# First projected tile made in the attention, and a new order of work in the output projection

**Profiler page.** How to read it: one execution, slowest core, us unless ns; L and a number is a source line. 1 busy time by engine, 2 the same in 40 slices (tenths; PEclk the granted TensorE clock), 3 DMA queues, 4 the chain that set the end, 5 groups by cost and what they waited for, 6 DMA issues and landing times.

```text
span 953.1 us, 20443 instructions; the slowest of 8 cores (941.1 to 953.1 us)
## 1 busy us (share of the span) xinstructions
PE 878.5 (92%) x6124; PEld 534.5 (56%) x6124; DVE 747.5 (78%) x1331; ACT 552.7 (58%) x1140; POOL 126.9 (13%) x147
## 2 busy tenths in 40 slices
PE   2798999999999897869799899999999999999996
PEld 1343455555555443327677376585775856748543
DVE  3875558888889268884789899797997979979883
ACT  1244497788778558777677167192580934908400
POOL 3321000000000367773000000000000000000000
PEclk9998999999999899979899999999999999999999
DMA  9986699989996248799957312021040210102002
GB/s 200 255 239 195 208 251 252 267 235 254 236 260 186 74 141 243 238 233 253 248 198 207 87 45 71 1 90 26 23 92 1 90 24 23 68 1 90 1 24 109
DMA packets 66169, 136.76 MB, mean 143 GB/s; under 512 B 23822, under 2 KB 34318, under 8 KB 66064
## 3 DMA queue, kind: packets, MB, share of 16 engines
q1 hardware_dynamic: 60096, 125.92, 45.3%
q0 software_dynamic: 5968, 9.55, 6.7%
HBM read 114.12 MB, written 25.17 MB: 146 GB/s over the span
## 4 chain that ended last, share of the span: by engine, by line
PE 49%; DVE 7%; issue 4%; DMA 2%; POOL 2%; ACT 2%; DVEq 0%; ACTq 0%; POOLq 0%
PE po L1199 21%; PE pb L1139 14%; PE po L1139 7%; PE po L1162 4%; DMA x3sp<-late 2%; DVE apar L1558 2%; PE po L1116 2%; PE pb L1199 1%; POOL late L962 1%; DVE st L1409 1%; DVE st L1410 1%; DVE st L1398 1%; ACT late L1246 1%; DVE st L1399 1%; DVE B2all L1541 0%
## 5 line engine op out<-in xcount | busy, mean ns | idle before, releaser
L1199 PE MATMUL po<-B2all,late 128*128 128x512 fp8e4 x960 | 212.5, 381 | 0.0
L1139 PE MATMUL pb<-x3w,w1r 128*128 128x258 bf16 x1368 | 178.1, 276 | 0.0
L1199 PEld LDWEIGHTS po<-B2all,late 128*128 128x128 bf16 x960 | 94.3, 98 | 110.9 <-issue 2.2
L1139 PEld LDWEIGHTS pb<-x3w,w1r 128*128 128x128 fp8e4 x1368 | 134.2, 98 | 22.8 <-issue 0.2
L495 ACT ACTIVATE Ex<-pS,negC 128x384 bf16<-128x384 f32 (+1 forms) x256 | 129.3, 567 | 30.1 <-PE pS L391 30.1
L1284 ACT CAST Ab<-pb 128x258 bf16<-128x258 f32 x171 | 63.6, 379 | 67.6 <-PE pb L1139 65.1
L1139 PE MATMUL po<-x3w,w1r 128*128 128x258 bf16 x680 | 90.3, 273 | 0.0
L1162 PE MATMUL po<-Ab,diag 128*128 128x256 bf16 x408 | 68.2, 276 | 18.1 <-ACT Ab L1284 10.6
L994 POOL TENSOR_TENSOR rsq<-vae,mhalf 128x1 f32<-128x1 f32 x16 | 9.4, 589 | 493.5 <-DVE vae L1484 480.8
L1139 PEld LDWEIGHTS po<-x3w,w1r 128*128 128x128 fp8e4 x680 | 66.2, 97 | 10.7
L1116 PE MATMUL po<-wvs,mid 128*128 128x512 bf16 x256 | 66.2, 405 | 3.8 <-ACT mid L1240 3.8
(11 more groups left out here) (173 smaller groups left out, 1469.3 us busy)
## 6 DMA issues: line engine op xcount, KB each, us to landing
wst<-w1t SPq DMA_DIRECT2D x38, 512.0 KB, 8.4
mid<-w2t SPq DMA_DIRECT2D x32, 512.0 KB, 5.6
xin<-w1t SPq DMA_DIRECT2D x26, 512.0 KB, 9.5
xin<-x SPq DMA_DIRECT2D x16, 512.0 KB, 8.1
xin<-w2t SPq DMA_DIRECT2D x16, 512.0 KB, 8.9
wst<-w2t SPq DMA_DIRECT2D x16, 512.0 KB, 8.9
mid<-x SPq DMA_DIRECT2D x16, 512.0 KB, 5.5
x2sp<-late SPq DMA_DIRECT2D x16, 512.0 KB, 7.6
```

The costliest lines, as they stand in the source:

```text
L1139: ins = e.matmul(pA[n % 3][:, 0:258], w1r[:, d * DH + h * 128:d * DH + (h + 1) * 128], x3w[s % 2][:, d * XP + 15:d * XP + 273], start=(d = ...
L1199: return e.matmul(pm(sm, i, ofs), H2q[sm % 2][:, h * TS + i * 128:h * TS + (i + 1) * 128], w2r[:, h * D + ofs * 512:h * D + (ofs + 1) * 51 ...
```

**Timings so far.**

| | us |
|---|---|
| time, median of 3 (lowest to highest) | 954.82 (953.51 to 955.64) |
| the profiled execution's own time | 954.74 |
| its span on the slowest core | 953.1 |
| spans of the cores | 941.1 to 953.1 |
| busy: TensorE / VectorE / ScalarE / GpSimd | 878.5 / 747.5 / 552.7 / 126.9 |

**Reference program.**

```python
x = x + layernorm(attn(layernorm(x)))      # 16 heads, window 128, then out @ wo + bo
x = x + layernorm(ffn(layernorm(x)))
# ffn: h = bit_linear(x, w1)               # 1024 -> 4096
#      h = silu(depthwise_conv1d(h, 3 taps))
#      bit_linear(h, w2)                   # 4096 -> 1024
# bit_linear(x, w): rows of x rounded to 8 bits by their largest magnitude,
#      w rounded to -1, 0, 1 by its mean magnitude, then x @ w.T
```

**Patch.** Tiles 0 to 3 are transposed in units 118 to 121 of the attention, copied by VectorE into the no longer needed normalised input, and tile 0 is multiplied in units 122 and later. VectorE, ScalarE and GpSimd go over the tiles one at a time. All x3 rows are scaled by VectorE (`x3_row`, which is `x3_odd` for every tile). GpSimd makes one diagonal group per two tiles between its power and its addition, and the others behind the tiles, with the last four x3 stores among them. x3 stores on the load queue go out one tile earlier. Eighteen steps of the feed-forward on ScalarE stand between the last tiles. The wait for the last three x3 stores moves from chunk 16 of the first slice to the first chunk of the second, and to VectorE's first scaling of the first slice. PSUM tiles are dealt out in another turn. `marked` signals without waiting; a later function waits. The core of the diff:

```diff
+    B1all = sb(whole, "B1all", [128, NC * T], BF16)
+    po_first = ps(whole, "po_first", [128, 1024], F32)
+    ones1 = sb(whole, "ones1", [2, 128], BF16)
+    s_o1, s_otr, s_oev, s_pomm = (sem(n) for n in ("s_o1", "s_otr", "s_oev", "s_pomm"))
...
+    aT_first = [B1r3[:, :, 1536 + t * 128:1664 + t * 128] for t in range(4)]
...
-    pQ = [ps(st1, f"pQ_{i}", [128, 512], F32) for i in range(2)]
+    pQ = [po_first[:, i * 512:(i + 1) * 512] for i in range(2)]
...
+            def row_transpose(t):
+                if t == 0:
+                    e.wait_ge(s_qe, NG)
+                    e.wait_ge(s_gr, NP)
+                e.wait_ge(s_no, NU // 2 - 8 + t // 2 + 1)
+                if t >= 2:
+                    e.wait_ge(s_oev, t - 1)
+                for c in range(NC):
+                    ins = e.transpose(pQ[t % 2].bitcast(BF16)[:, c * 128:(c + 1) * 128],
+                                      B2[t][:, c * 128:(c + 1) * 128], iden[:])
+                ins.then_inc(s_otr, 1)
+
+            def first_product(m):
+                ofs, c = m // 9, m % 9
+                if m == 0:
+                    e.wait_ge(s_oev, 4)
+                    e.wait_ge(s_wo, 64)
+                    e.wait_ge(s_brow, 1)
+                    e.wait_ge(s_o1, 1)
+                if c < NC:
+                    e.matmul(pQ[ofs][:, :], aT_first[0][:, c, :],
+                             wvs[:, c * D + ofs * 512:c * D + (ofs + 1) * 512],
+                             start=(c == 0), stop=False)
+                else:
+                    ins = e.matmul(pQ[ofs][:, :], ones1[:, :], borow[:, ofs * 512:(ofs + 1) * 512],
+                                   start=False, stop=True)
+                    if ofs == 1:
+                        ins.then_inc(s_pomm, 1)
...
+                if 118 <= u < 122:
+                    row_transpose(u - 118)
+                if u >= 122:
+                    first_product(2 * (u - 122))
+                    first_product(2 * (u - 122) + 1)
...
+            def row_evac(t):
+                e.wait_ge(s_otr, t + 1)
+                e.tensor_copy(aT_first[t], pQ[t % 2].bitcast(BF16).rearrange("p (c q) -> p c q", q=128)
+                              ).then_inc(s_oev, 1)
...
+    po4 = [ps(ffnw, "po4_0", [128, 1024], F32), po_first, ps(ffnw, "po4_2", [128, 1024], F32)]
+    po = [po4[(t + 1) % 3] for t in range(NT)]
+    pA = [pb[0], pb[1], po[NT - 3][:, 0:512]]
+    pC = po[NT - 3][:, 512:1024]
+    pM = [po[t][:, k * 512:(k + 1) * 512] for t in (NT - 2, NT - 1) for k in range(2)]
...
-        e.wait_ge(s_x3a if t % 2 == 0 else s_x3d, t // 2 + 1)
+        e.wait_ge(s_x3d, t + 1)
...
-            for k in range(6):
+            e.wait_ge(s_oc, 1)
+            for t in range(NT + 2):
+                if t >= 2:
+                    x2_power(t - 2)
+                if t < NT:
+                    o_power(t)
+                    if 2 <= t and t % 2 == 0:
+                        diagonals(t // 2 - 1)
+                    x2_add(t)
+            for k in (7, 8):
                 diagonals(k)
-            e.wait_ge(s_o1, 1)
-            for P in range(NPR + 1):
-                if P < NPR:
-                    o_power(2 * P)
-                if P >= 1:
-                    x2_power(2 * P - 2)
-                if P < NPR:
-                    o_power(2 * P + 1)
-                if P >= 1:
-                    x2_power(2 * P - 1)
-                if P < NPR:
-                    x2_add(2 * P)
-                    x2_add(2 * P + 1)
-                    if P >= 1:
-                        diagonals(5 + P)
-            for k in range(6 + NPR - 1, 16):
+            x3_store(e, NT - 4)
+            x3_store(e, NT - 3)
+            for k in (9, 10, 11):
                 diagonals(k)
-            for t in range(NT - 4, NT):
-                x3_store(e, t)
+            x3_store(e, NT - 2)
+            diagonals(12)
+            x3_store(e, NT - 1)
+            for k in (13, 14, 15):
                 diagonals(k)
...
-                if t >= 4:
-                    x3_store(e, t - 4)
+                if 3 <= t < NT - 1:
+                    x3_store(e, t - 3)
...
-            o_transpose(0)
-            o_transpose(1)
-            e.matmul(po4[2][:, 0:32], ones2[:, :], wsum[:, 32:64], start=True, stop=True).then_inc(s_mmm, 1)
-            for t in range(NT):
-                if t + 2 < NT:
+            e.matmul(po[2][:, 0:32], ones2[:, :], wsum[:, 32:64], start=True, stop=True).then_inc(s_mmm, 1)
+            for t in range(1, NT):
+                if 4 <= t + 2 < NT:
                     o_transpose(t + 2)
-                e.wait_ge(s_oev, t + 1)
+                if t >= 4:
+                    e.wait_ge(s_oev, t + 1)
...
                 if n == 1:
+                    e.wait_ge(s_y, NT - 1)
+                if n == HCH + 1:
                     e.wait_ge(s_y, NT)
...
                 if n == 16:
                     for t in range(NT - 4, NT):
                         x2_stored(e, t)
+                    e.wait_ge(s_x2agg, NT)
+                if n == HCH:
                     for t in range(NT - 3, NT):
                         x3_stored(e, t)
-                    e.wait_ge(s_x2, NT)
-                    e.wait_ge(s_x2agg, NT)
-                    e.wait_ge(s_qsc, NT)
-                    e.wait_ge(s_x3d, NT // 2)
...
             items = itertools.chain(ffn_act(), last_half())
-
-            def take(n):
-                for _ in range(n):
+            between = {NT - 2: 2, NT - 1: 2, NT: 5, NT + 1: 5, NT + 2: 4}
+            for t in range(NT + 3):
+                if 2 <= t < NT + 2:
+                    centre(t - 2)
+                if t >= 3:
+                    back_scale(t - 3)
+                    round_x3(t - 3)
+                if 4 <= t + 2 < NT:
+                    o_evac(t + 2)
+                if t < NT:
+                    y_scale(t)
+                for _ in range(between.get(t, 0)):
                     next(items)
...
+            def row_moments(t):
                 e.wait_ge(s_pomm, t + 1)
+                e.bn_stats(st12[0][:, 0:6], po[t][:, 0:512])
+                return marked(e.bn_stats(st12[0][:, 6:12], po[t][:, 512:1024]))
...
+            for t in range(NT + 3):
+                if t < NT:
+                    moments = row_moments(t)
+                if 2 <= t < NT + 2:
+                    peak = x3_max(t - 2)
+                if t < NT:
+                    row_variance(t, moments)
+                if 1 <= t <= NT:
+                    x2_moments(t - 1, 0)
+                if 2 <= t < NT + 2:
+                    bound = x3_bound(t - 2, peak)
+                if 1 <= t <= NT:
+                    moments2 = x2_moments(t - 1, 1)
+                if 2 <= t < NT + 2:
+                    x3_scale(t - 2, bound)
+                if 1 <= t <= NT:
+                    mean = x2_mean(t - 1, moments2)
+                if t >= 3:
+                    x3_row(t - 3)
+                if 1 <= t <= NT:
+                    x2_variance(t - 1, mean)
...
+                if s == 0:
+                    for t in range(NT - 3, NT):
+                        x3_stored(e, t)
```

More of the change, by code:

```diff
@@ L141, in build_nc @@
     st1 = contextlib.ExitStack()
-    B1all = sb(st1, "B1all", [128, NC * T], BF16)
     B1 = [B1all[:, c * T:(c + 1) * T] for c in range(NC)]
     B1r3 = B1all.ap().rearrange("p (c t) -> p c t", t=T)
+    aT_first = [B1r3[:, :, 1536 + t * 128:1664 + t * 128] for t in range(4)]
     VA = [sb(st1, f"VA{j}", [128, H * 65], BF16) for j in range(NJ)]
@@ L671, in normalise @@
                                 rd4.to_broadcast([128, 2, 2, 64]), ALU.mult).then_inc(s_no, 1)
+            def row_evac(t):
+                e.wait_ge(s_otr, t + 1)
+                e.tensor_copy(aT_first[t], pQ[t % 2].bitcast(BF16).rearrange("p (c q) -> p c q", q=128)
+                              ).then_inc(s_oev, 1)
             e.memset(mh1[:, :], -0.5)
+            e.memset(ones1[:, :], -1.0).then_inc(s_o1, 1)
             e.memset(ones2[:, :], 1.0).then_inc(s_ones, 1)
@@ L715, in _ @@
                         next(work, None)
+                if 119 <= u < 123:
+                    row_evac(u - 119)
             for _ in work:
@@ L721, in build_nc @@
     ffnw = contextlib.ExitStack()
-    w1r = sb(ffnw, "w1r", [128, NC * DH], F8)
+    w1r = B1all.ap().bitcast(F8)
     w2r = B2all.ap().bitcast(F8)
@@ L735, in w1_load @@
     def w1_load(e, q, i):
-        dst = w1r.ap().rearrange("p (d n) -> p d n", n=DH)
+        dst = w1r.rearrange("p (d n) -> p d n", n=DH)
         src = dw1f.rearrange("p (d n) -> p d n", n=DH)
@@ L772, in build_nc @@
     t16f = [mid12.ap().bitcast(I16)[:, (4 + i) * D:(5 + i) * D] for i in range(2)] + [t16x[:, :]]
-    st12 = sb(st4, "st12", [128, 12], F32)
+    st12 = [sb(st4, f"st12_{i}", [128, 12], F32) for i in range(2)]
     veA = [sb(st4, f"veA_{i}", [128, 1], F32) for i in range(2)]
@@ L785, in build_nc @@
     mulB = sb(st4, "mulB", [128, 2], F32)
-    ones1 = sb(st4, "ones1", [2, 128], BF16)
```

(133 more changed lines are left out.)

**Effect.** About level: a run takes 0.33% less time than it did.

The changed kernel takes 951.94 us (median of 13 runs) against 954.9 us for the kernel before in the same runs: a ratio of 0.9967, 95% interval 0.9956 to 0.9977. The profiled execution has a span of 950.5 us against 953.1 us. So the direction was right and the size was a quarter of the forecast.

The account below looks back on a forecast made before the run. No single engine was taken to bound the kernel: tiles loop over VectorE, ScalarE and GpSimd, then TensorE waits for stores. Front 4, loop nothing, behind it 8 to 10, about 12 us: 942.5 us, range 933 to 951.

Parts of the forecast that it names:

- The loop: From tile 3's statistics to tile 15's: 5.9 to 6.1 us a tile, VectorE the bound, so no gain.
- The front: Attention's last normalisation to the first tile statistics: with tile 0 projected inside the attention, about 4 to 5 us gained.
- The tail: Behind the loop: the store wait moves one slice later, VectorE's last row perhaps 436 us; 8 to 10 us gained.
- The strongest way to the other side: In the loop: serial waits of the new order stretch a tile to 7 us, ending near 959 us; slower had 0.07.

**Why the prediction was right in direction and four times too large.**

- **Main cause of the measured outcome.** The new order put a small VectorE instruction, the update of the x2 variance, just behind the start of GpSimd's addition in every second tile, and there it takes 2.31 us instead of 0.15 us. It is held until the addition ends. With that instruction alone rewritten as two that read one SBUF tensor each and not two, in the same place, the kernel took 939.64 us instead of 951.94 us: the wait cost 12.3 us of a gain that would have been 15.
- **The loop: the step that failed.** The forecast was 5.9 to 6.1 us a tile against 5.95 before, so neither gain nor loss, with VectorE as the bound. Measured were 6.54 us, 7.1 us lost over the 12 tiles from 3 to 15, on all eight cores. Without the wait it was 5.51 us: the finer order gains 5.3 us over these tiles, where nothing was granted to it, even with all x3 rows on VectorE. The wait takes 12.4 us there. What was missed is that VectorE's busy time was summed as if it were independent of what GpSimd does in the same moment. The 15 us gained without the wait are near the forecast's 12, but they are made up in another way, with about a third of them from the loop.
- **The front.** Forecast: 4 to 5 us. Tile 0's statistics came 1.9 us earlier on the slowest cores (328.94 against 330.84 us), tile 3's 2.8 us. By the medians of the eight cores it is 3.2 and 4.2 us. The time from the attention's last normalisation to the first statistics fell from 10.9 to 2.1 us, and that normalisation came later, by 6.9 us on the slowest cores and 5.2 us by the medians, where about 6 were estimated. The mechanism holds, and at tile 3 the medians give the forecast size.
- **The tail.** Forecast: last x3 row at about 436 us, and 8 to 10 us gained behind the loop. The row began at 445.73 us, 2.6 us later than before, because the loop ended later (by 4.2 us) and because the store of row 12, issued 9 us after that row was made, took 10.6 us to land. That this store would hold the row was forecast; the time at which it would let it go was 10 us too early. From tile 15's statistics to the last step of the first slice's maxima 6.6 us were gained on the slowest cores (1.6 to the end of row 15, 5.0 behind it) and 5.0 us by the medians of the eight cores, with most of it ahead of the row's end. On the slowest cores VectorE waited behind the row 3.7 us for loads of w2, against 6.3 us before, and not at all for ScalarE's signs, against 4.1 us before; what shortened the stretch ahead of it was not tried by itself. TensorE, which was to gain 5.5 us there at least, still stood 5.6 us in one wait, against 4.8 before. The wait of chunk 16 for stores did go, as forecast, but a wait behind VectorE's late row took its place, and the size was below the range.
- **The strongest way to the other side**, as the forecast saw it, was that serial waits of the new order stretch a tile to 7 us and the kernel ends near 959 us. It named the loop, and the loop did stretch, to 6.54 us, but by one instruction and not by the order's hand-overs, and the two ends held 9.4 us against it (2.8, 1.6 and 5.0 on the slowest cores).
- **The store.** With the store of row 12 put on the load queue alone the kernel took 950.78 us, 1.2 us less, which lies within the spread: the last row was issued 8.1 us earlier and then itself took 5.13 us instead of 0.49 us beside GpSimd's diagonals, so it ended only 3.4 us earlier.

Why the long update falls on the tiles with a diagonal was read and not tried: beside a diagonal the x3 row ahead of it takes 0.63 instead of 0.49 us and ends 0.3 us behind the diagonal, and the update then comes 0.05 us behind the addition's start instead of 0.11 us ahead of it.

**What to carry to other kernels.**

When work is reordered between VectorE and GpSimd, ask of each VectorE instruction on the chain what GpSimd runs at that moment, how many SBUF tensors the instruction reads and how wide it is: 256 numbers could cost 2.3 us here. A group's mean hides this (1,230 ns from single ones of 0.15 and 2.30 us); look at the single instructions, and suspect any whose end falls on the end of a GpSimd instruction. The cheapest cure may be another kind of instruction in the same place, as it was here.

**What the runs showed of the hardware.**

- VectorE's update with two SBUF inputs, begun 0.05 us behind the start of GpSimd's 2.35 us addition, ended with it, and the wait is booked as its own busy time; two updates with one SBUF input and one column, begun at the same point, took 0.14 us each beside the addition. The Trainium skill, "SBUF — State Buffer", section "Who interferes with whom", says that a VectorE instruction with two SBUF inputs contends with a GpSimd instruction that reads SBUF. The Trainium skill, "SBUF — State Buffer", section "Summary: rules for kernel authors", says that the one which is issued second is blocked until the first ends. The traces agree: 0.15 us when first, 2.31 us when second. That the number of inputs decides it, and not the kind of the instruction, no run here tried by itself.
- A wide VectorE instruction with one SBUF input and one output there was held too: the x3 row (128x1024, int16 to bf16) took 5.13 us against 0.49 us where it began beside a diagonal, and ended 0.3 us behind the end of the third diagonal that it met, with the issue of a store between. Beside the end of a single diagonal, on one core of the changed kernel, it took 1.19 us and ended 0.3 us behind it. The Trainium skill, "SBUF — State Buffer", section "Who interferes with whom", says that `tensor_scalar` can run in a mode that uses both ports and then contends. The row agrees, while the 128x1 ones above did not wait; but by the Trainium skill's rule named above, in the Summary section, it would wait for the first diagonal alone, and the measured wait went on through two more.
- Statistics and maxima ran beside GpSimd's addition as fast as without it: 0.68 and 1.22 us at 400.58 and 401.46 us of the changed kernel, inside the addition, and 0.67 and 1.22 us at 408.28 and 409.15 us, where no addition ran.
